# Sum over the states by accumulating fp32 transposes, with y, z and the gate by tokens

**Trace summary.** The page is one execution under the profiler, slowest core; times in us unless marked ns, Lnnn a source line. Parts: engine busy times, 40 slices in busy tenths (PEclk is TensorE's granted clock), DMA queues, the critical chain, the costliest instruction groups (busy, mean ns, idle before and its releaser), DMA issues. The chain is left out here.

```text
span 827.9 us, 12503 instructions
## 1 busy us (share of the span) xinstructions
PE 668.0 (81%) x4188; PEld 389.1 (47%) x4188; DVE 624.1 (75%) x1564; ACT 353.0 (43%) x855; POOL 489.1 (59%) x346
## 2 busy tenths in 40 slices
PE   7997688768888688888686787788899899998754
PEld 4332233223333233333222232777788888887643
DVE  3432799979999799998999995145667676676756
ACT  2426455834557445574344353233333333333221
POOL 0550899999999999999999991000113031130323
PEclk9999599999999999999999999555555555555555
DMA  9002233324333233432334320000000000000000
GB/s 366 21 0 70 88 115 108 102 74 126 107 120 102 63 120 115 118 102 62 123 100 127 101 69 0 1 2 2 2 2 6 2 5 5 2 4 2 5 5 6
DMA packets 26159, 52.81 MB, mean 64 GB/s; under 512 B 2928, under 2 KB 4080, under 8 KB 25712
## 3 DMA queue, kind: packets, MB, share of 16 engines
q1 hardware_dynamic: 26096, 52.02, 19.7%
HBM read 50.96 MB, written 1.05 MB: 63 GB/s over the span
## 5 line engine op out<-in xcount | busy, mean ns | idle before, releaser
L912 PE MATMUL PS<-hC,cf 128*128 128x512 f32 x512 | 257.0, 625 | 55.7 <-DVE hC L1008 29.6
L947 ACT ACTIVATE PS<-dt,Aneg 128x512 f32<-128x512 f32 x256 | 165.6, 681 | 139.1 <-DVE p L1018 91.7
L974 POOL TENSOR_TENSOR mid<-dtu,Brow 128x1024 f32<-128x1024 f32 x86 | 202.1, 2366 | 11.2 <-DVE dtu L468 11.2
L1018 DVE TENSOR_TENSOR_SCAN p<-PS,mid 128x1024 f32<-128x1024 f32 x86 | 195.6, 2281 | 13.0 <-issue 9.9
L912 PEld LDWEIGHTS PS<-hC,cf 128*128 128x128 f32 x512 | 96.2, 197 | 177.8 <-issue 82.3
L1425 PE MATMUL PS<-hp,Wh 128*128 128x8 f16 x2540 | 93.5, 170 | 31.6 <-DVE hp L1501 29.3
L1425 PEld LDWEIGHTS PS<-hp,Wh 128*128 128x128 bf16 x2540 | 84.9, 106 | 51.5 <-DVE hp L1501 47.4
L1018 DVE TENSOR_TENSOR_SCAN ring<-PS,ring 128x1024 f32<-128x1024 f32 x42 | 95.7, 2278 | 6.9 <-issue 5.3
L974 POOL TENSOR_TENSOR ring<-dtu,Brow 128x1024 f32<-128x1024 f32 x42 | 99.4, 2367 | 0.9 <-DVE ring L1018 0.9
L1460 ACT ACTIVATE gt<-PS 128x32 f32<-128x32 f32 x128 | 25.2, 197 | 128.4 <-PE PS L1425 126.9
L1329 POOL TENSOR_TENSOR tail_conv<-tail_conv,tail_pass 128x128 f32<-128x128 f32 x7 | 3.3, 465 | 125.8 <-DVE tail_pass L1294 125.8
(11 more groups left out here) (273 smaller groups left out, 971.5 us busy)
## 6 DMA issues: line engine op xcount, KB each, us to landing
Brow<-rows_bc SPq DMA_DIRECT2D x128, 256.0 KB, 3.2
Crow<-rows_bc SPq DMA_DIRECT2D x36, 256.0 KB, 3.3
p<-pack SPq DMA_DIRECT2D x1, 4133.0 KB, 17.2
cb<-conb SPq DMA_DIRECT2D x1, 1184.0 KB, 19.6
p<-pack SPq DMA_DIRECT2D x1, 1024.0 KB, 8.0
p<-pack SPq DMA_DIRECT2D x1, 528.5 KB, 3.9
rows_bc<-dtr SPq DMA_DIRECT2D x4, 128.0 KB, 2.4
y<-res SPq DMA_DIRECT2D x8, 64.0 KB, 1.6
```

The source lines that it names most:

```text
L912: eng.matmul(PS[:, YB[h], :], ident, hC[g % RING][:, h, :], start=(n == 0), stop=(n == NS - 1), skip_group_check=True).then_inc(s_y, 1)
L947: eng.activation(PS[:, AB[g % 2] + h, :], dt_[:, c % 2, h, :], ACT.Exp, scale=Aneg[:, c % 2, n + h * NS:n + h * NS + 1]).then_inc(s_da, 1)
L974: eng.tensor_tensor(dBu[g % RING], dtu[:, c % 2, :, :], Brow[:, g % 4, :].unsqueeze(1).to_broadcast([128, 2, HALF]), ALU.mult)\
L1018: eng.tensor_tensor_scan(flat(hst[g % RING]), flat(a), flat(dBu[g % RING]), 0.0, ALU.mult, ALU.add)\
```

**Timings so far.**

| what | value |
|---|---|
| time, median of 3 runs | 830.12 us (829.1 to 830.42) |
| profiled execution, its own time | 829.65 us |
| its span | 827.9 us |
| TensorE busy | 668.0 us (81%) |
| VectorE busy | 624.1 us (75%) |
| ScalarE busy | 353.0 us (43%) |
| GpSimd busy | 489.1 us (59%) |
| mean granted TensorE clock | 0.789 |

**Computes.**

```python
def step(h, ins):
    dt_t, B_t, C_t, u_t = ins
    dA = jnp.exp(dt_t[..., None] * A)
    h = dA * h + (dt_t * u_t)[..., None] * B_t[:, None, :]
    y = jnp.einsum('bdn,bn->bd', h, C_t)
    return (h, y)
...
y = ys.transpose(1, 0, 2) + uc * Dp
y = y * _silu(z)
return jnp.einsum('bld,ed->ble', y, Wout)
```

**Modification.** Each hC tile is taken as the stationary operand in pieces of 128 tokens, and turned by a matmul in transpose mode that accumulates in PSUM: eight per state. Bank q of y then holds, by tokens on partitions, two sequences with 256 channels each. `add_u` and the matmul that makes z swap their operands to give the same layout. After the gate, eight plain transposes per pass turn the gated y back to channels, ScalarE copies them to a new buffer `back`, and the output matmul reads that. The later steps of the previous pass's end move by a slot or so. (A scope around the router's buffers is moved too, to make room for `back`.)

```diff
@@ -320,8 +322,10 @@
                         eng.wait_ge(f_z, 2 * cf + 1)
                     else:
                         eng.wait_ge(f_spv, 2 * cf + 2)
-                    eng.matmul(X, w("WinzT_" + tag)[:, h * 128:(h + 1) * 128],
-                               uin[d][:, th * HB:(th + 1) * HB, DC - 1:], start=True, stop=True).then_inc(f_zp, 1)
+                    for b in range(2):
+                        mm = eng.matmul(X[:, b * DI:(b + 1) * DI], uin[d][:, th * HB + 2 * h + b, DC - 1:],
+                                        w("WinzT_" + tag), start=True, stop=True, skip_group_check=True)
+                    mm.then_inc(f_zp, 1)
                 elif m in (10, 11, 19, 20):
                     which, h = (0, m - 10) if m < 12 else (1, m - 19)
                     name, width = (("WxBD_", BD), ("WxC_", 3 * NS))[which]
@@ -352,28 +356,34 @@
                     h = m - 23
                     if h == 0:
                         eng.wait_ge(k_yz, 2 * cb + 2)
-                        eng.wait_ge(prep_pool, POOL_BACK)
                         if cf is not None:
                             eng.wait_ge(f_part, 3 * cf + 3)
                         else:
                             eng.wait_ge(f_part, 12)
                             eng.wait_ge(k_rstd, 2 * cb)
                             eng.wait_ge(k_x1, cb // 2)
-                    mm = eng.matmul(X, WoC[:, cb % 2, h, :], yz[:, h, :], start=(h == 0), stop=(h == 1))
-                    if h:
-                        mm.then_inc(k_o, 1)
+                    else:
+                        eng.wait_ge(k_back, 2 * cb + 1)
+                    for b in range(HB):
+                        mm = eng.transpose(X[:, b * 128:(b + 1) * 128],
+                                           yz[:, b // 2, b % 2 * DI + h * 128:b % 2 * DI + (h + 1) * 128], ident)
+                    mm.then_inc(k_turn, 1)
                 elif m == 25:
+                    eng.wait_ge(k_back, 2 * cb + 2)
+                    eng.wait_ge(prep_pool, POOL_BACK)
+                    for h in range(2):
+                        mm = eng.matmul(X, WoC[:, cb % 2, h, :], back[:, h, :], start=(h == 0), stop=(h == 1))
+                    mm.then_inc(k_o, 1)
+                elif m == 26:
                     eng.wait_ge(k_sq, cb + 1)
                     eng.wait_ge(k_cen, cb + 1)
                     eng.matmul(X, meanw, sq[:, :], start=True, stop=True).then_inc(k_var, 1)
-                elif m in (29, 30) and cb % 2 == 1:
-                    i = m - 29
-                    if i == 0:
-                        eng.wait_ge(k_rstd, 2 * cb + 1)
-                    eng.wait_ge(k_n, cb + i)
-                    mm = eng.matmul(X, WfG[:, i, :], lnout[i][:, :], start=(i == 0), stop=(i == 1))
-                    if i:
-                        mm.then_inc(k_fuse, 1)
+                elif m == 30 and cb % 2 == 1:
+                    eng.wait_ge(k_rstd, 2 * cb + 1)
+                    for i in range(2):
+                        eng.wait_ge(k_n, cb + i)
+                        mm = eng.matmul(X, WfG[:, i, :], lnout[i][:, :], start=(i == 0), stop=(i == 1))
+                    mm.then_inc(k_fuse, 1)
 
         def side_act(eng, m, cb, cf):
 
@@ -436,16 +446,20 @@
                 eng.wait_ge(f_e, 2 * cf + 2)
                 eng.activation(spl[:, h, :], spe[:, h, :], ACT.Ln, bias=eps[:, 2:3]).then_inc(f_ln, 1)
             if cb is not None:
-                if m == 24:
+                if m in (23, 24):
+                    h = m - 23
+                    eng.wait_ge(k_turn, 2 * cb + h + 1)
+                    eng.activation(back[:, h, :], X, ACT.Copy).then_inc(k_back, 1)
+                elif m == 25:
                     eng.wait_ge(k_o, cb + 1)
                     pos(eng, k_n, cb)
                     eng.activation(sq[:, :], X, ACT.Square).then_inc(k_sq, 1)
                     eng.activation(cen[:, :], X, ACT.Copy).then_inc(k_cen, 1)
-                elif m == 25:
+                elif m == 26:
 
                     eng.wait_ge(k_var, cb + 1)
                     eng.activation(sd[:, :], X, ACT.Ln, bias=eps[:, 0:1]).then_inc(k_rstd, 1)
-                elif m == 26:
+                elif m == 27:
                     eng.wait_ge(k_rstd, 2 * cb + 1)
                     eng.activation(sd[:, :], sd[:, :], ACT.Exp, scale=-0.5).then_inc(k_rstd, 1)
 
@@ -827,6 +843,7 @@
         midway = mid[:, :, :].rearrange("p (r h) t -> p r h t", h=2)
         more = sb("ring", [128, 2, 2, HALF])
         hCs = sb("hC", [128, RING, 2, HALF])
+        back = sb("back", [128, 2, HALF])
         Brow = sb("Brow", [128, 4, HALF])
         Crow = sb("Crow", [128, 2, HALF])
         dBu = [midway[:, 0], midway[:, 1], more[:, 0]]
@@ -908,14 +925,24 @@
                         pos(eng, k_yz, 2 * c)
                         eng.wait_ge(f_z, 2 * c + 2)
                     product_done(eng, g)
-                    for h in range(2):
-                        eng.matmul(PS[:, YB[h], :], ident, hC[g % RING][:, h, :], start=(n == 0), stop=(n == NS - 1),
-                                   skip_group_check=True).then_inc(s_y, 1)
-
-                def add_u(c, h):
-
-                    eng.matmul(PS[:, YB[h], :], diagD[:, c % 2, h, :], uc[:, c % 2, h, :], start=False, stop=False,
-                               skip_group_check=True)
+                    for q in range(2):
+                        for b in range(2):
+                            for h in range(2):
+                                at = b * DI + h * 128
+                                mm = eng.matmul(PS[:, YB[q], at:at + 128],
+                                                hC[g % RING][:, h, (2 * q + b) * 128:(2 * q + b + 1) * 128], ident,
+                                                start=(n == 0 and at == 0), stop=(n == NS - 1), is_transpose=True,
+                                                skip_group_check=True)
+                        mm.then_inc(s_y, 1)
+
+                def add_u(c, q):
+
+                    for b in range(2):
+                        for h in range(2):
+                            at = b * DI + h * 128
+                            eng.matmul(PS[:, YB[q], at:at + 128],
+                                       uc[:, c % 2, h, (2 * q + b) * 128:(2 * q + b + 1) * 128], diagD[:, c % 2, h, :],
+                                       start=False, stop=False, skip_group_check=True)
 
                 eng.wait_ge(loaded["picks"], 16)
                 for g in range(ALL):
```

More of the change, by code:

```diff
@@ L266, in build @@
             sem("back_" + n) for n in ("yz", "o", "sq", "cen", "var", "rstd", "n", "fuse", "x1"))
+        k_turn, k_back = sem("back_turned"), sem("back_by_channel")
         def seqs(ap):
@@ L473, in normalise @@
         def normalise(eng, m, cb):
-            if m == 28:
+            if m == 29:
                 d = cb % 2
@@ L524, in build @@
         scopes.append(ExitStack())
-        r0 = Router("r0")
         m_a, m_b, m_act, m_mul, m_acc, m_in, m_rev = (sem("moe_" + n)
@@ L529, in build @@
         mG, mS = mid[:, 0:2, :], mid[:, 2:4, :]
+        scopes.append(ExitStack())
+        r0 = Router("r0")
+        scopes.pop().close()
         first = {th: min(j for j, u in enumerate(units) if u[0] == th) for th in range(2)}
```

**Predicted.** GpSimd was taken to set the pace in the passes (102.60 of 103.00 us); at the end, 2.6 us more and 0.5 less gave net 2 us, with a little lost at pass changes 832.5 us, range 828 to 868.

**Effect.** The kernel now needs 0.78% more time.

The changed kernel takes 836.32 us (836.19 to 837.07), the kernel before in the same comparison 830.22 us. The ratio is 1.0078, with a 95% interval of 1.0061 to 1.0096: slower by 0.8%, inside the range that was given. The profiled execution took 836.27 us with a span of 834.5 us, 6.6 us more than the span before.

What follows compares the result with a forecast made beforehand.

Steps and rivals of the forecast that it cites:

- cheaper sums are worth nothing inside a pass: In the four passes: GpSimd sets the pace, so TensorE's sums cost only once TensorE passes about 103 us.
- One instruction a transpose: Each state's sum on TensorE: eight weight loads at 197 ns, 1.6 us a state; held much likelier than two instructions.
- the 70 us: TensorE's work in a pass: 32 x 1.6 us plus about 19 us of other work, hidden under the pass.
- The dear branch: Two instructions for each transpose: 3.2 us a state, TensorE 120 us a pass, the kernel near 898 us.
- The clock in the passes: TensorE's granted clock may fall; at half speed a pass would near or exceed 103 us.
- The 5 to 30 us: Possible cost of stretches in the passes where TensorE runs at half speed.
- The sum at the end of the last pass: Serial end after the last pass: a shorter last sum against added transposes and copies, net 2 us more.
- last sum 0.5 us shorter: End of the last pass: VectorE's 2.08 us wait for the last sum may shrink by 0.5 us.
- turns and copies 2.6 us longer: Between gate and output matmul: two turns of about 0.7 us and two copies of 0.6 us, in series.

**Why the prediction was right, and which term was off.**

**The main cause.** The change made the kernel slower by 0.8% (836.32 against 830.22 us) because it lengthened the serial end of the last pass, from the start of the gate (VectorE's product of y and z) to the next stage, from 10.45 to 17.72 us. About 3.25 us are the two turns of the gated y back to channels (four transposes each) with ScalarE's copies. About 4.0 us are indirect: during gate, turns and copies TensorE does little, its granted clock falls from 1.00 (2.4 GHz, 508 to 511 us) to 0.50 (1.2 GHz, 512 to 524 us), and the unchanged matmuls behind run slow, the output matmul in 3.78 us instead of 1.98. With the turns and copies left out at that one place the kernel took 829.62 us beside 829.32 for the kernel before. With them kept and three useless matmuls laid into TensorE's idle time around them it took 832.18 us beside 829.18, the clock at 1.00, the output matmul at 1.98 us and the serial end at 13.70 us.

**That cheaper sums are worth nothing inside a pass: right.** The sums took 71 us less of TensorE's time over the kernel (257.0 to 185.8), and the gate after the last pass began 0.24 us earlier in the one trace of each kernel, which is no more than runs of one kernel differ by. In the second pass GpSimd was busy 102.60 of 103.00 us before and after. With plain matmuls in the transposes' place TensorE was busy 86.45 us of that pass instead of 70.34, and GpSimd's 102.65 us still filled it. No run made GpSimd's work smaller, so that it alone sets the pace is read from the traces; VectorE, at 98 us, is close behind, and in the last pass it is the busier of the two (98.99 us against 93.58 before the change).

**One instruction a transpose: right.** The price of 1.6 us for the eight transposes of a state's sum, from 197 ns a weight load, was too high at full clock (eight take 1.04 us busy there) and too low at half (1.97). So it was luck that the 70 us worked out from it for TensorE in a pass were met (70.34 us in the second, at a mean clock of 0.81). The dear branch, two instructions a piece, 3.2 us a sum and 898 us in all, was wrong as a price: plain pieces of two instructions each take 2.05 us, and the kernel with them 836.95 us. (Its own terms add up to 121 us a pass and nearer 904 us.) The mean time of one load is no spacing between loads: in the changed kernel the 1024 loads of the sums have a mean of 178 ns, 182 us in sum, but a busy time of only 158.4 us, so they overlap.

**The clock in the passes: foreseen, and harmless.** It fell from 0.96 to 0.98 down to 0.65 to 0.81, as was feared, but no pass grew, since TensorE's 68 to 73 us stayed under 103. The 5 to 30 us set against it were not needed; nothing else in the prediction accounts for a range up to 868 us, and it is in part luck that a cost from another place fell inside it. The Trainium skill, "TensorE: Matmul & The Clock Gate", section "Part 4: PE-mode transpose", says that a transpose does not count as busy for the clock gate in the way that a matmul does, and that full speed does not engage for it. The rows agree in direction only: with the same pieces as plain matmuls the clock in the second pass was 0.98, with transposes 0.81; but TensorE was also less busy (70.34 us against 86.45), and no run separates the two. Against it, from 502.7 to 508.4 us the changed kernel ran 24 transposes and one bf16 matmul with hardly a pause, and in that stretch the granted clock rose from 0.50 to 1.00.

**The sum at the end of the last pass: right in kind, off in size, and this is the step that failed.** It read: last sum 0.5 us shorter, turns and copies 2.6 us longer, net 2 us, 832.5 us in all. The wait for the last sum was indeed 0.46 us shorter (2.08 to 1.62), but by luck: TensorE was at half clock until 507 us, and with the last pass filled and the clock at 1.00 that wait was 1.19 us, so 0.89 shorter. The turns and copies took 3.26 us, since ScalarE's load of its function table, 1.28 us, stood between the two copies; with that load moved ahead they took 2.69. The larger error: everything behind the turns was priced at the clock of before. The output matmul was put at 1.98 us and took 3.78, and the matmuls of the mean and the fusion lost 0.94 and 1.27 us more. The clock had been named as a danger for the passes, where there was room, and not for the serial end, where there is none. The 4 us were the larger half of the loss.

**My first explanation fell too.** I took the low clock at the end for an inheritance of the thin load in the pass. With that load thickened by useless matmuls the clock was 1.00 up to the gate and still fell behind it (835.1 us); with the turns gone it was 0.55 up to the gate and 0.99 in the 6 us behind it (829.62 us). What counts most is what TensorE does in the few microseconds of the turns. The thin load before is worth about one microsecond: without turns the clock fell too, but only at 515 us, and with the last pass filled as well it held at 1.00 up to 520 us (828.75 us). Whether its idle time or the short transposes in them weigh more was not separated: the added matmuls changed both. In the kernel with the table load moved, one run of four took 832.92 us, with the output matmul at 1.98 us, and three took about 836. Why they differ is open.

**What to carry to other kernels.**

Before making an engine's work cheaper, look whether that engine sets the pace: 71 us saved on TensorE were worth about 0.24 us here, because GpSimd and VectorE filled the passes. A change of layout is paid for where its way back lies in series, at the last pass, where nothing is left to run beside it. And a new stretch in which TensorE only waits or does small pieces should be priced together with the matmuls behind it at half clock; three useless matmuls in the gaps shortened the serial end by 4.0 us (17.72 to 13.70) in the traces, and the kernel by 3.1 us with each taken from the kernel before beside it.

**What the runs showed of the hardware that was not expected.**

- The granted clock can change over within the few microseconds of a dependent chain, both ways. With the last pass filled it was 1.00 from 500 to 509 us, and the output matmul begun at 512.67 us took 3.10 us. With the turns left out it was 0.55 from 500 to 509 us and 0.99 in the 6 us behind.
- fp32 transposes accumulate in PSUM among plain fp32 matmuls (those of `add_u`, in the same banks), and eight of 128 columns take 1.04 us busy at full clock and 1.97 at half; the same pieces as plain fp32 matmuls, two instructions each, take 2.05 at full clock. So at half clock the transposes cost about what the plain pieces cost at full.
- Extra work made a kernel faster: 832.18 us with three useless matmuls against 836.32 without, 3.0 and 6.1 us over the kernel before beside each.
